# A routed transformer block on one core: probabilities carried to slots by a matmul, gate rows written batch by batch, row statistics and the last four tiles reordered

### What does this kernel compute?

```python
# x: [8, 512, 256] float32; 16 heads of 16; 8 experts of width 1024
mod = (silu(c) @ wmod).reshape(8, 6, 1, 256)            # one set per batch
sa, ca, ga, sb, cb, gb = six slices of mod               # ga, gb: |.| kept at 0.25 or more
h = layernorm(x) * (1 + ca) + sa
x = x + ga * attention(h)                                # causal, RoPE, biases; output projection
h = layernorm(x) * (1 + cb) + sb
logits = h @ switch_w + switch_b
p = softmax(logits); route = argmax(p)                   # one expert per token
y = gelu(h @ w1[route] + b1[route]) @ w2[route] + b2[route]
out = x + gb * (y * max(p))
```

### Which lines change?

The probability no longer is an element of the row in DRAM. It is split into three f16 parts, multiplied into the table `in_tile`, and 32 more matmuls with the one-hot table `in_row` put it into slot order in PSUM, from which `slot_p` is formed; the split of `b2` and the first of the three products now stand ahead of the token table. The gate rows are written in eight transfers of 512 KB, one after every fourth unit, instead of one of 4096 KB ahead of the first weight piece. In a unit, the row statistics on VectorE follow the copy of the new queries instead of the residual, and GpSimd's part of the row follows the second weight piece. In the tail, each of the last four tiles has its own `att_t`, the four transposes stand ahead of the four output projections, and VectorE takes the normalising step of the last five rows and all of the last two.

```diff
 LEAD = 5
-ROW = 3 * D + 1
-AT_X1, AT_GATE, AT_P = D, 2 * D, 3 * D
+ROW = 3 * D
+AT_X1, AT_GATE = D, 2 * D
+P_SCALE = 1024.0
 NB = 4
 LAG = 7
...
-        att_t = sb("att_t", [P, 2, KC, P])
+        att_t = sb("att_t", [P, QT, KC, P])
...
 
-            sp.dma_start(row_dram[:, AT_GATE:AT_GATE + D].rearrange("(b s) d -> b s d", b=B),
-                         mods_dram[0][:, None, :].to_broadcast([B, S, D])).then_inc(gate_rows_saved, 16)
+            def spread_gate(b):
+
+                sp.dma_start(row_dram[b * S:(b + 1) * S, AT_GATE:AT_GATE + D],
+                             mods_dram[0, b, :].partition_broadcast(S)).then_inc(gate_rows_saved, 16)
 
...
                 if U % 4 == 1 and U // 4 + 3 < B:
                     load_xs(U // 4 + 3)
+                if U % 4 == 2:
+                    spread_gate(U // 4)
                 if U % 4 == 0 and U >= 8:
                     b = U // 4 - 2
                     store_rows(b)
...
-            sp.wait_ge(gate_rows_saved, 16)
+            sp.wait_ge(gate_rows_saved, 16 * B)
...
-            def modulate_row(Y):
-
-                par, t = place(Y)
+            def row_power(Y):
                 at = Y % 2
                 pool.wait_ge(row_var, Y + 1)
                 nc.gpsimd.tensor_tensor(row_rstd[:, at:at + 1], row_eps[:, at:at + 1], neg_half[:, :], ALU.pow).then_inc(row_rs, 1)
+
+            def row_hat(Y):
+                par, t = place(Y)
+                at = Y % 2
+                if t == 0:
+                    ge(pool, rows_stored[par], 16 * (Y // (2 * QT)))
+                pool.wait_ge(row_rs, Y + 1)
+                nc.gpsimd.tensor_scalar(rows[:, par, t, 0:D], rows[:, par, t, D:2 * D], row_mv[:, at, 0:1], row_rstd[:, at:at + 1],
+                                        ALU.subtract, ALU.mult).then_inc(hat_done, 1)
+
+            def row_modulate(Y):
+
+                par, t = place(Y)
                 if t == 0:
                     pool.wait_ge(mods_loaded[par], 16 * (Y // (2 * QT) + 1))
-                    ge(pool, rows_stored[par], 16 * (Y // (2 * QT)))
                 h = rows[:, par, t, 0:D]
-                pool.wait_ge(row_rs, Y + 1)
-                nc.gpsimd.tensor_scalar(h, rows[:, par, t, D:2 * D], row_mv[:, at, 0:1], row_rstd[:, at:at + 1],
-                                        ALU.subtract, ALU.mult).then_inc(row_hat, 1)
-                pool.wait_ge(row_hat, Y + 1)
+                pool.wait_ge(hat_done, Y + 1)
                 nc.gpsimd.tensor_tensor(h, h, mod_rows[:, par, 1, :], ALU.mult).then_inc(scaled_done, 1)
                 pool.wait_ge(scaled_done, Y + 1)
                 nc.gpsimd.tensor_tensor(h, h, mod_rows[:, par, 2, :], ALU.add).then_inc(h_done, 1)
@@ -456,11 +469,20 @@
                 low_piece(2 * U)
                 clear_future(U, 2)
                 clear_future(U, 3)
+                low_piece(2 * U + 1)
                 if U >= QT + 1:
-                    modulate_row(U - QT - 1)
-                low_piece(2 * U + 1)
-            for Y in range(NT - QT - 1, NT):
-                modulate_row(Y)
+                    row_power(U - QT - 1)
+                    row_hat(U - QT - 1)
+                    row_modulate(U - QT - 1)
+            first = NT - QT
+            row_power(first - 1)
+            row_modulate(first - 1)
+            row_power(first)
+            row_power(first + 1)
+            row_modulate(first)
+            row_power(first + 2)
+            row_modulate(first + 1)
+            row_power(first + 3)
...
                 o = ps[:, KC * P:KC * P + D]
                 mm(o, ones3[:, :], bias3[:, 3 * D:4 * D], start=True, stop=False, skip_group_check=True)
                 for k in range(KC):
-                    last = mm(o, att_t[:, X % 2, k, :], w_o[:, k, :], start=False, stop=(k == KC - 1), skip_group_check=True)
+                    last = mm(o, att_t[:, X % QT, k, :], w_o[:, k, :], start=False, stop=(k == KC - 1), skip_group_check=True)
                 last.then_inc(o_ps, 1)
...
             tokens_first(NU - 1)
             pe.wait_ge(max_done, NSHOT * NU)
             h_transposes(NT - LAG, ps_max[:, 1, :])
-            h_transposes(NT - LAG + 1, ps_max[:, 0, :])
             pe.wait_ge(exp_done, NSHOT * NU)
             pe.wait_ge(att_done, NU)
             for X in range(NT - QT, NT):
                 att_transposes(X, tail_banks[X % QT])
-                if X == NT - QT + 1:
-                    pe.wait_ge(htr_kept, NT - LAG + 1)
-                    h_transposes(NT - QT - 1, ps_max[:, 1, :])
-                    logit_products(B - 2, ps_max[:, 1, :])
+            h_transposes(NT - LAG + 1, ps_max[:, 0, :])
+            for X in range(NT - QT, NT):
                 project_out(X, tail_banks[X % QT])
+            pe.wait_ge(htr_kept, NT - LAG + 1)
+            h_transposes(NT - QT - 1, ps_max[:, 1, :])
+            logit_products(B - 2, ps_max[:, 1, :])
             logit_transposes(B - 2, ps_max[:, 1, :])
             for X in range(NT - QT, NT):
...
                     keep_kt(T, ps_a[:, :])
             keep_u(NU - 1)
             keep_h(NT - LAG, ps_max[:, 1, :])
-            keep_h(NT - LAG + 1, ps_max[:, 0, :])
             for X in range(NT - QT, NT):
                 keep_att(X, tail_banks[X % QT])
-                if X == NT - QT + 1:
-                    keep_h(NT - QT - 1, ps_max[:, 1, :])
-                    keep_logit_t(B - 2, ps_max[:, 1, :])
+            keep_h(NT - LAG + 1, ps_max[:, 0, :])
+            keep_h(NT - QT - 1, ps_max[:, 1, :])
+            keep_logit_t(B - 2, ps_max[:, 1, :])
             keep_logits(B - 2, ps_max[:, 1, :])
...
                 dve.wait_ge(x1_done, Y + 1)
                 nc.vector.bn_stats(row_bn[:, :], rows[:, par, t, D:2 * D]).then_inc(row_stats, 1)
                 dve.wait_ge(row_stats, Y + 1)
-                ge(dve, h_done, Y - 1)
+                ge(dve, hat_done, Y - 1)
                 nc.vector.bn_aggr(row_mv[:, at, :], row_bn[:, :]).then_inc(row_mv_done, 1)
                 dve.wait_ge(row_mv_done, Y + 1)
                 nc.vector.tensor_scalar(row_eps[:, at:at + 1], row_mv[:, at, 1:2], LN_EPS, None, ALU.add).then_inc(row_var, 1)
@@ -1082,7 +1103,6 @@
                         maxima(V, s)
                     if s == 0 and X > 0:
                         residual(X - 1, ps_nd)
-                        row_statistics(X - 1)
...
@@ -1098,18 +1118,46 @@
                     negated(V)
                 if T < NT:
                     keep_qt(T, ps_b[:, :])
+                if X > 0:
+                    row_statistics(X - 1)
                 if T + 1 < NT:
                     modulate(T + 1, ps_nd)
-            residual(NT - QT - 1, ps_nd)
-            row_statistics(NT - QT - 1)
+
+            def row_hat(Y):
+                par, t = place(Y)
+                at = Y % 2
+                dve.wait_ge(row_rs, Y + 1)
+                if t == 0:
+                    ge(dve, rows_stored[par], 16 * (Y // (2 * QT)))
+                nc.vector.tensor_scalar(rows[:, par, t, 0:D], rows[:, par, t, D:2 * D], row_mv[:, at, 0:1], row_rstd[:, at:at + 1],
+                                        ALU.subtract, ALU.mult).then_inc(hat_done, 1)
+
+            def row_modulate(Y):
+                par, t = place(Y)
+                h = rows[:, par, t, 0:D]
+                dve.wait_ge(hat_done, Y + 1)
+                nc.vector.tensor_tensor(h, h, mod_rows[:, par, 1, :], ALU.mult).then_inc(scaled_done, 1)
+                dve.wait_ge(scaled_done, Y + 1)
+                nc.vector.tensor_tensor(h, h, mod_rows[:, par, 2, :], ALU.add).then_inc(h_done, 1)
+
+            first = NT - QT
+            residual(first - 1, ps_nd)
+            row_statistics(first - 1)
             divide(NU - 1)
-            for X in range(NT - QT, NT):
+            row_hat(first - 1)
+            for X in range(first, NT):
                 residual(X, tail_banks[X % QT])
                 row_statistics(X)
+                if X > first:
+                    row_hat(X - 1)
+            dve.wait_ge(h_done, NT - 2)
+            row_modulate(NT - 2)
+            row_hat(NT - 1)
+            row_modulate(NT - 1)
...
+        p_half = sb("p_half", [P, 3, NT], F16)
+        p_parts = sb("p_parts", [P, NT, 3, NSLOT_T], F16)
...
             nc.gpsimd.memset(slots[:, :, :], 0.0).then_inc(slots_clear, 1)
             pool.wait_ge(slots_clear, 1)
-            pool.wait_ge(gate_saved, 16)
             pool.wait_ge(slots_found, 1)
             for j in range(NB):
                 fetch(j)
@@ -1211,19 +1260,21 @@
                           start=(T == 0), stop=(T == NT - 1))
             done.then_inc(token_ps, 1)
 
+            pe.wait_ge(p_parts_done, 3)
+            for T in range(NT):
+                done = mm(ps_rank[:, 0:3 * NSLOT_T], in_row[:, T, :], p_parts[:, T, :, :].rearrange("p a j -> p (a j)"),
+                          start=(T == 0), stop=(T == NT - 1))
+            done.then_inc(p_ps, 1)
...
             nc.scalar.activation(tmp, shifted, ACT.Exp).then_inc(exp_done, 1)
```

(64 more changed lines are left out.)

### What did one profiled run look like?

One profiled execution on the slowest core, in us unless ns is written; L12 is line 12 of the kernel. 1 busy time (PEld: TensorE's weight loads), 2 busy tenths in 40 slices (PEclk: granted clock), 3 DMA queues, 4 the chain that ended last, 5 costly groups with the idle time before them and its releaser, 6 DMA issues. The chain is left out here.

```text
span 894.5 us, 20475 instructions
## 1 busy us (share of the span) xinstructions
PE 739.5 (83%) x7220; PEld 431.0 (48%) x7220; DVE 615.5 (69%) x1260; ACT 492.7 (55%) x984; POOL 417.3 (47%) x539
## 2 busy tenths in 40 slices
PE   4945899999999999999998787510398999999994
PEld 3422344444544444445444333310376777777772
DVE  4753688989888889898886662380166676676674
ACT  1321878777888788878787765100143443443441
POOL 3311444666767676767675657600222333333331
PEclk9977899999999999999998997555699999999998
DMA  6066233224525327244252272298222223122200
GB/s 215 3 117 150 76 95 96 72 71 126 130 71 159 97 71 184 72 125 106 72 155 77 72 166 95 75 417 325 72 60 83 79 83 90 55 77 89 64 23 1
DMA packets 60175, 95.39 MB, mean 107 GB/s; under 512 B 10548, under 2 KB 43437, under 8 KB 59056
## 3 DMA queue, kind: packets, MB, share of 16 engines
q1 hardware_dynamic: 50880, 77.25, 29.0%
q0 software_dynamic: 4992, 16.81, 6.3%
q10 hardware_dynamic: 4208, 0.03, 0.3%
HBM read 67.39 MB, written 34.52 MB: 114 GB/s over the span
## 5 line engine op out<-in xcount | busy, mean ns | idle before, releaser
L1005 DVE TENSOR_REDUCE row_max<-ps_max 128x2 f32<-128x1024 f32 (+2 forms) x192 | 199.9, 1041 | 35.6 <-PE ps_max L577 34.0
L832 ACT ACTIVATE prob<-ps_sc 128x1024 f32<-128x1024 f32 (+1 forms) x192 | 169.1, 881 | 72.4 <-PE ps_sc L604 69.9
L392 POOL TENSOR_SCALAR_AFFINE_SELECT prob<-prob 128x512 f32<-128x512 f32 x128 | 83.4, 651 | 163.3 <-ACT prob L832 163.3
L1421 PE MATMUL ps_h<-tok_t,w_all 128*128 128x128 f16 x1872 | 156.1, 220 | 3.0 <-issue 1.8
L1421 PEld LDWEIGHTS ps_h<-tok_t,w_all 128*128 x1872 | 131.6, 98 | 44.0 <-issue 4.9
L104 POOL DMA_INDIRECT slots<-row_dram,token x39 | 41.7, 1068 | 192.6 <-DVE y L1522 148.2
L1437 PE MATMUL ps_y<-w_all,hid_hi 128*128 x312 | 118.4, 381 | 0.9 <-DVE hid_lo L1508 0.9
L1477 ACT ACTIVATE hid<-ps_h,b_t 128x128 f32<-128x128 f32 x312 | 88.7, 371 | 49.7 <-PE ps_h L1421 49.6
L617 PE MATMUL ps_pv<-prob,v_sb 128*32 128x512 f32 (+3 forms) x1024 | 99.1, 460 | 0.1
L1468 ACT ACTIVATE tok_t<-ps_x 128x256 f16<-128x256 f32 x39 | 14.9, 383 | 145.3 <-PE ps_x L1406 145.3
L570 PE MATMUL ps_max<-k_t,q_t 64*128 64x256 f16 (+3 forms) x512 | 70.5, 313 | 25.2 <-DVE row_max L1005 20.9
(11 more groups left out here) (254 smaller groups left out, 1336.2 us busy)
## 6 DMA issues: line engine op xcount, KB each, us to landing
raw<-w SPq DMA_DIRECT2D x64, 256.0 KB, 3.2
w_dram<-halves SPq DMA_DIRECT2D x64, 256.0 KB, 3.4
w_all<-w_dram SPq DMA_DIRECT2D x8, 2048.0 KB, 24.0
row_dram<-rows SPq DMA_DIRECT2D x8, 1024.0 KB, 7.1
xs<-x SPq DMA_DIRECT2D x8, 512.0 KB, 4.8
rows<-x SPq DMA_DIRECT2D x8, 512.0 KB, 7.0
row_dram<-mods_dram SPq DMA_DIRECT2D x1, 4096.0 KB
mod_rows<-mods_dram SPq DMA_DIRECT2D x8, 384.0 KB, 12.5
```

Of the source, the lines that this page charges most:

```text
L392: nc.gpsimd.affine_select(out=diag, in_=diag, compare_op=ALU.is_ge, fill=0.0, base=0, pattern=[[0, HG], [1, P]], channel_multiplier=-1).th ...
L832: nc.scalar.activation(p_kb[:, :, first * L:(first + n) * L], ps_sc[:, :, 0:n * L], ACT.Exp, scale=SCALE).then_inc(exp_done, 1)
L1005: nc.vector.tensor_reduce(dst, ps_max[:, :, 0:n * L].rearrange("p j (m l) -> p j m l", m=n), AX.X, ALU.max).then_inc(max_done, 1)
L1421: last = mm(o, w[:, :, k, f, :][:, bass.ds(e, 1), :].rearrange("p e m -> p (e m)"), tok_t[:, j % 2, part, k, :], start=(n == 0 and f % HF ...
```

### What were the times without the change?

| | PE | DVE | ACT | POOL |
|---|---|---|---|---|
| busy, us | 739.5 | 615.5 | 492.7 | 417.3 |
| share of the span | 83% | 69% | 55% | 47% |

### What was predicted before the run?

The prediction took attention units and experts to be bound by TensorE, with one chain setting the end between them. It summed 898.6 - 19 - 11.5 - 4.5 - 4 = 859.6, so 859 us, range 848 to 872 us.

### What happened to the run time?

Faster: a run takes 4.3% less time than it did.

The changed kernel took 858.7 us (median of 9 runs, 854.71 to 864.01). The kernel before, on the same chips, took 897.4 us (median of 10). The ratio is 0.9571, with a 95% interval of 0.9548 to 0.9594. The profiled execution took 859.59 us, its span is 857.8 us.

A forecast was written before the change was run, and what follows sets the result against it.

The forecast's parts named there:

- Routing: Between attention units and experts: without the probabilities' store the first gather goes 20 us earlier, block ends 1 us later; -19 us.
- Start: First weight piece: ScalarE idles 12.5 us behind 4096 KB of gate rows; eight 512 KB transfers fit between pieces; -11.5 us.
- Units: Attention units: statistics fall into VectorE's gap for the new tile's transposes, maxima come earlier for TensorE; -4 us.
- Tail: After the units: projections stop alternating with transposes and a copy, the last row's steps leave GpSimd; -4.5 us.
- The way to the slower side: Gathers crawl behind weights, routing gains nothing; statistics delay TensorE 1 us in 27 units; 910 us; slower chance 0.02.

### Why the total was right and its terms were not

The forecast was 859 us with a range of 848 to 872, and the kernel took 858.7 us. The mechanisms named were at work, but their sizes were off in both directions, and the total was hit because the errors cancelled.

The main cause of the 38.7 us is not one thing but four waits, in serial stages, of 7 to 12 us each. In the traces the start (the first of the 32 attention units) gave 11.3 us, the other units 11.1, the tail 7.5 and the routing part 8.6, while the expert part took 1.4 us back and the setup 0.4: 36.7 us of span. Each was put back by itself or in a pair (in brackets the ratio to the kernel before on the same chip, 0.9571 for the whole change): with the units' order undone the kernel took 867.7 us (0.9726), with the tail's part 866.5 (0.9659), with the probabilities in the rows of DRAM again 867.3 (0.9701), and with these and the single transfer of the gate rows 880.4 (0.9826).

**Routing: forecast 19 us, measured 8.6.** The forecast took all of the 20 us by which the first gather could start earlier, less 1 us at the block's end. The step that failed is what it left unsaid, that the gathers would land as fast there as they had before. The store of the probabilities did hold them for 20 us (21.21 us from the token table to the first gather before, 1.18 after). But it was through only 2.4 us after the last of the 16 MB of weights. Issued 20 us earlier, the gathers fall into the stream of weights: they took up to 14.9 us to land instead of 4.4, and from the first gather to the expert part 19.9 us went by instead of 8.7. So 20.0 - 11.2 leave 8.8 us, and 8.6 with 0.2 lost ahead of the token table. In every kernel the expert part began 0.46 to 0.47 us after the last of these gathers had landed. With the weights of the last three experts issued after the routing part, the gathers landed in 4.9 us at most, the expert part began 37.7 us after the start of routing instead of 48.3, and the kernel took 845.5 us (ratio to the kernel before 0.9461 against 0.9571 of the change). The Trainium skill, "DMA: Bandwidth & Descriptors", section "Queues, rings and completion order", says that each DMA engine takes turns between its queues packet by packet; the slower landing beside the weights agrees with it. The arithmetic added for the probabilities (32 matmuls, 3.38 us from the first to the last) cost nothing, since it ended at about 583.3 us of the span, while the gathers were under way until 597.

**Start: forecast 11.5 us, measured 11.3, by half the reason.** ScalarE did wait 12.5 us for the first weight piece behind the 4096 KB of gate rows. Splitting that transfer, the forecast's remedy, was enough but not needed: with one transfer ahead of the pieces and rows of 3072 bytes the first unit took 15.6 us, as with eight transfers. The probability as a 769th element had made the rows 3076 bytes long, and in the stretch in which the gate rows were written the DMA engines moved 136 to 139 GB/s instead of 206; the first piece landed 42.9 us after its issue instead of 30.6. With the old row length and one transfer the first unit took 27.8 us, with the old row length and eight transfers 15.0. Either of the two moves removes the stall, and together they bring it only once.

**Units: forecast 4 us, measured 11.1.** The mechanism was right: VectorE's statistics moved out from between two maxima into a gap in which it waited for the new tile's transposes (29.7 us of such waiting before, 14.2 after), and TensorE's idle time for the maxima fell from 14.1 to 5.6 us. The size was taken from that idle time alone. In the steady units, 5 to 27, it was 5.8 us. The last four units added 5.3, which the forecast did not have: they have no new tile to prepare, TensorE is busy for 9.5 to 13.3 us of each, with idle time between (of the 14.17 us ahead of them it was busy for all), and the granted clock falls in some of them. The four units of the kernel before (columns: window, its length, busy us of PE, PEld, DVE, ACT and POOL with their instructions, granted clock, DMA share, GB/s):

```profile
478.71:494.47 15.76, 13.29 (x128) 6.36 (x127) 9.29 (x15) 10.81 (x19) 7.99 (x10) 0.78 0.26 79
494.47:508.17 13.70, 10.89 (x110) 5.01 (x109) 8.88 (x14) 9.62 (x16) 8.18 (x10) 0.88 0.25 75
508.17:521.84 13.67, 10.88 (x110) 5.00 (x109) 8.87 (x14) 9.63 (x16) 8.17 (x10) 0.88 0.55 155
521.84:535.68 13.84, 10.19 (x126) 4.94 (x125) 8.98 (x14) 9.87 (x17) 8.14 (x10) 1.00 0.63 131
```

and of the changed kernel:

```profile
462.01:475.79 13.78, 10.64 (x128) 5.67 (x127) 9.65 (x15) 10.78 (x19) 8.06 (x10) 1.00 0.47 113
475.79:487.69 11.90, 9.49 (x110) 4.58 (x109) 8.47 (x15) 9.60 (x16) 7.97 (x10) 1.00 0.27 90
487.69:501.87 14.18, 12.07 (x110) 5.44 (x109) 8.47 (x15) 9.63 (x16) 8.02 (x10) 0.76 0.75 175
501.87:513.67 11.80, 10.09 (x126) 4.95 (x125) 8.46 (x14) 9.76 (x17) 7.98 (x10) 1.00 0.52 138
```

After the change, units at the full clock take 11.8 to 11.9 us (the first of the four 13.8), and the one in which the clock fell took 14.2. The clock fell in three of four before, and in one of four after. Order and clock each have a part. With VectorE's statistics in their old place and the clock at 0.87 to 0.88 such a unit took 13.7 us, with the statistics in the new place and the clock at 0.87 it took 13.0; at the full clock the last unit took 12.1 and 11.8. That makes 0.3 to 0.7 us a unit for the order, 1 to 3 us of the 5.3 (an estimate); the rest goes with the clock and with one store. The store: the last unit of the kernel before took 13.84 us at the full clock, and there ScalarE waited 1.1 us for the store of a weight piece. The same wait, of 0.9 and 1.3 us, is in both kernels that had the longer rows in DRAM back but kept the new order (last unit 12.8 and 13.2 us at the full clock), and it is absent with rows of 3072 bytes and the old order; so it goes with the row length. With the statistics and GpSimd's row back in their old places, the four units took 56.1 us at a clock of 0.87 to 0.89. Why the clock falls in one unit and not in the next is not settled: in the six kernels with the new order, whose units run the same instructions, it fell in none, one or two of the four units, and the four took 50.7 to 53.5 us. The single figure of 5.3 us is therefore good to a few us only. And the new order took about 1.5 us back in the tail, which lasted 21.4 us with the old order of the units and 22.9 with the new.

**Tail: forecast 4.5 us, measured 7.5.** The forecast named two reasons, that the projections no longer take turns with transposes and that the last row's steps leave GpSimd. With both put back the tail took 30.5 us, against 22.9. Before, each projection waited for its own transposes and copy, so that the four took 14.3 us from the first to the last; after, the copies were through and the four ran in 4.9 us without a gap. But the second reason weighs more than the forecast gave it. With the old tail put back, the last projection ended 17.0 us into the tail and GpSimd's last row 25.7, since GpSimd worked off the last four rows one after another in 14.2 us; with VectorE sharing them the last row was done at 18.1. An estimate from these traces: the changed kernel has the statistics of the first of the four tiles 9.2 us into the tail, and with 14.2 us of GpSimd's rows and the 4.8 us from the last row to the routing part its tail would take about 28 us with GpSimd alone for the rows. Then some 5 of the 7.5 us belong to VectorE's share and 2 to 3 to the order of the products; no run separates them. The granted clock was 0.50 in the stretch of the projections before and 1.00 after. It is not the main cause: the old tail took as long at 0.80 to 0.88 in its first 19 us, where the faster projections were followed by the same end of GpSimd's rows.

**The way to the slower side** did not come: GpSimd's gathers crawled, as feared, but still gained 8.6 us, and TensorE's wait for the maxima fell with the statistics in the gap (14.1 to 5.6 us).

### What carries over to other kernels?

When a wait is removed and the work behind it moves earlier, look at what runs in the stretch it moves into: here the released gathers met the tail of a 16 MB load, and more than half of the 20 us were lost to it until part of that load was moved behind them. Before a stall is put down to the size of a transfer, look at its rate: an extra 4 bytes per row cost as much as the transfer's length. When two engines' work is moved in one change, price the moves as a pair, since one alone can be worse than none (by 6.7 us in the steady units here).

### What did the runs show of the hardware that was not expected?

- While 1024-byte pieces were written into rows of 3076 bytes in DRAM, the DMA engines moved 136 to 139 GB/s, and with rows of 3072 bytes 206 GB/s, at DMA shares of 0.66 to 0.69. The stores of 1 MB of rows landed after a median of 7.1 us in the kernel before and 4.8 us in the changed one; with the rest of the change kept and only the longer rows and the stored probabilities back it was 5.7 us, and with rows of 3072 bytes but the old order of the units 5.5 us, so each explains a part.
- 4096 probabilities of 4 bytes, 16 KB in all, took 42.4 us to land beside the weights.
- VectorE's addition of two SBUF tiles took 0.43 us alone and 0.92 us when GpSimd's addition had started 0.09 us before it. Between 150 and 450 us of the changed kernel and of the one with VectorE's statistics alone put back, 27 such additions were slowed, to 0.49 to 1.00 us, and each ended 0.28 to 0.29 us after GpSimd's operation. Where VectorE's addition started first, by 0.05 us, it took 0.43 us and GpSimd's 0.96 instead of 0.72. The Trainium skill, "SBUF — State Buffer", section "SBUF: two separate sides", describes a port pair that a VectorE operation with two SBUF inputs and a GpSimd operation that reads SBUF can only hold in turn, whichever starts first; this case agrees.
- The gathers of 128 rows, issued by GpSimd, took 3.7 to 4.9 us on quiet DMA engines and up to 14.9 us beside the weights.
